# Last stage over four PSUM banks and four u buffers, and a reordered VectorE queue in the first hop

## What was changed

In stage D the tiles rotate over four banks instead of two (`ps_u` and the `ps_sum` pair, which the stage did not use), so a transpose waits for the copy of the tile four back instead of two back. The u rows have four buffers of four tiles instead of two (the two new ones lie over tiles that earlier stages used), and each is loaded up to three groups ahead. The index columns of gathers and scatters are staged for a whole step of eight tiles at the first slot of the step before, instead of four at a time. In stage A VectorE's `copy_u`, the copy of the product of a sum out of `ps_u`, stands ahead of `dense_copy` in every slot instead of behind it.

```diff
-        tailx_idx = [sb(f"tailx_idx{k}", [P, G], i32) for k in range(2)]
+        tailx_idx = [sb(f"tailx_idx{k}", [P, Q], i32) for k in range(2)]
...
-        u_in = [t[:, :].rearrange("p (k d) -> p k d", d=D) for t in keys_bc]
+        u_in = [t.rearrange("p (k d) -> p k d", d=D) for t in
+                (keys_bc[0][:, :], keys_bc[1][:, :], tails_found[:, :, :].rearrange("p q c -> p (q c)"),
+                 listed[:, :, :].rearrange("p t f -> p (t f)")[:, 0:G * D])]
...
+        ps_tail = ps_u + ps_sum
...
-            def load_u(g, half, n=G):
-                until(sp, cy_copied, G * g - G)
+            def load_u(g, part, n=G):
+                until(sp, cy_copied, G * g - 3 * G)
...
             def step_d(d, s, par):
                 store_before(s, par, 0)
                 load_ahead(s, par, 0)
+                store_before(s, par, 1)
                 if not isinstance(d, int) or d > 0:
-                    load_u(2 * d + 1, 1)
-                store_before(s, par, 1)
+                    load_u(2 * d + 3, (2 * par + 3) % 4)
                 load_ahead(s, par, 1)
-                load_u(2 * d + 2, 0)
                 store_before(s, par, 2)
                 load_ahead(s, par, 2)
+                load_u(2 * d + 4, 2 * par)
...
             for k in range(STEP):
                 store_before(STEPS, 1, k)
-            load_u(2 * D_STEPS - 1, 1)
-            load_u(2 * D_STEPS, 0)
...
             def turn_d(n, q, d):
                 pe.wait_ge(tailx_in[q], 16 * d + 16)
-                until(pe, cy_copied, n - 1)
+                until(pe, cy_copied, n - 3)
...
-                    last = pe.transpose(ps_u[q % 2][:, c * P:(c + 1) * P], rows_in[q][:, c * P:(c + 1) * P], ident[:, :])
+                    last = pe.transpose(ps_tail[q % G][:, c * P:(c + 1) * P], rows_in[q][:, c * P:(c + 1) * P], ident[:, :])
...
@@ stage A on VectorE @@
-                    dense_copy(s, q)
                     if not isinstance(a, int) or a > 0 or q >= 3:
                         copy_u(e - 3, (q + 1) % 2, (q - 3) % Q, 16 * (a if q >= 3 else a - 1))
+                    dense_copy(s, q)
...
@@ stage D on VectorE @@
-                    if q % G == 2 and (not isinstance(g, int) or g + 2 <= LAST_GROUP):
+                    if q == 0 and (not isinstance(d, int) or d < D_STEPS):
+                        for k in range(Q):
+                            until(dve, tailx_in[k], 16 * d)
+                        columns(tailx_idx[1 - par][:, :], tail_node, Q * d + Q, Q).then_inc(tailx_staged, 1)
+                    if q == 0 and (not isinstance(d, int) or d > 0):
                         for k in range(G):
-                            dve.wait_ge(tailx_in[G * half + k], 16 * d + 16)
-                        columns(tailx_idx[half][:, :], tail_node, G * g + 2 * G, G).then_inc(tailx_staged, 1)
-                    if q % G == 2 and (not isinstance(g, int) or 2 <= g <= LAST_GROUP + 2):
-                        for k in range(2):
-                            until(dve, scattered[2 * half + k], 32 * (d - 1))
-                        columns(tailo_idx[half][:, :], early_node, G * g - 2 * G, G).then_inc(tailo_staged, 1)
+                            until(dve, scattered[k], 32 * (d - 2))
+                        columns(tailo_idx[1 - par][:, :], early_node, Q * d - Q, Q).then_inc(tailo_staged, 1)
```

More of the change, by code:

```diff
@@ L192, in gnn_program @@
         scatter_idx = [sb(f"scatter_idx{k}", [P, Q], i32) for k in range(2)]
-        tailx_idx = [sb(f"tailx_idx{k}", [P, G], i32) for k in range(2)]
-        tailo_idx = [sb(f"tailo_idx{k}", [P, G], i32) for k in range(2)]
+        tailx_idx = [sb(f"tailx_idx{k}", [P, Q], i32) for k in range(2)]
+        tailo_idx = [sb(f"tailo_idx{k}", [P, Q], i32) for k in range(2)]
         latex_idx = sb("latex_idx", [P, 1], i32)
@@ L315, in gnn_program @@
         tailx_in = sems("tailx_in", Q)
-        u_loaded = sems("u_loaded", 2)
+        u_loaded = sems("u_loaded", 4)
         ta_psum = sem("ta_psum")
@@ L574, in _ @@
             sp.wait_ge(keys2_loaded, 16 * (2 * n_groups - FIRST_GROUPS + B_STEPS + 2))
-            def load_u(g, half, n=G):
-                until(sp, cy_copied, G * g - G)
-                sp.dma_start(u_in[half][:, 0:n, :], tile_rows(u_dram, G * g, n)).then_inc(u_loaded[half], 16)
+            def load_u(g, part, n=G):
+                until(sp, cy_copied, G * g - 3 * G)
+                sp.dma_start(u_in[part][:, 0:n, :], tile_rows(u_dram, G * g, n)).then_inc(u_loaded[part], 16)
             def step_d(d, s, par):
@@ L582, in step_d @@
                 load_ahead(s, par, 0)
+                store_before(s, par, 1)
                 if not isinstance(d, int) or d > 0:
-                    load_u(2 * d + 1, 1)
-                store_before(s, par, 1)
+                    load_u(2 * d + 3, (2 * par + 3) % 4)
                 load_ahead(s, par, 1)
-                load_u(2 * d + 2, 0)
                 store_before(s, par, 2)
                 load_ahead(s, par, 2)
-            load_u(0, 0)
-            load_u(1, 1)
+                load_u(2 * d + 4, 2 * par)
+            for g in range(4):
+                load_u(g, g)
             for d in range(2):
@@ L607, in _ @@
             extra = late_count(sp)
-            load_u(2 * D_STEPS + 1, 1, 1)
+            load_u(2 * D_STEPS + 1, (2 * D_STEPS + 1) % 4, 1)
             with sp.Fori(0, extra + 1) as j:
@@ L795, in _, with gather_d @@
             LAG = 3 * G
-            def gather_d(n, q, group):
-                if q % G == 0:
-                    pool.wait_ge(tailx_staged, group + 1)
+            def gather_d(n, q, d, par):
+                if q == 0:
+                    pool.wait_ge(tailx_staged, d + 1)
                     limit(N)
@@ L803, in gather_d, with scatter_d @@
                 limit(N)
[L804 to L808, removed]
+                gather(rows_in[q][:, :], x[:, :], tailx_idx[par][:, q:q + 1], tailx_in[q])
+            def scatter_d(n, q, d, par):
+                if q == 0:
+                    pool.wait_ge(tailo_staged, d + 1)
                     limit(N)
@@ L811, in scatter_d @@
                 limit(N)
-                scatter(out[:, :], co[q], tailo_idx[q // G][:, q % G:q % G + 1], scattered[q // 2])
+                scatter(out[:, :], co[q], tailo_idx[par][:, q:q + 1], scattered[q // 2])
             def await_stores(turn, par):
@@ L818, in await_stores, with step_d @@
                     limit(N)
-            def step_d(d, turn=None, par=None, gathers=LATE0):
+            def step_d(d, turn, par, gathers=LATE0):
                 for q in range(Q):
@@ L823, in step_d @@
                     if not isinstance(n, int) or n + G < gathers:
-                        gather_d(n + G, (q + G) % Q, 2 * d + q // G + 1)
-                    if q == G and turn is not None:
+                        ahead = q // G
+                        gather_d(n + G, (q + G) % Q, d + ahead, (par + ahead) % 2)
+                    if q == G:
                         await_stores(turn, par)
                     if not isinstance(n, int) or LAG <= n < REAL + LAG:
-                        scatter_d(n - LAG, (q + G) % Q, 2 * d + q // G - 3)
+                        back = 2 - q // G
+                        scatter_d(n - LAG, (q + G) % Q, d - back, (par + back) % 2)
             for k in range(G):
@@ L835, in _ @@
             for k in range(G):
-                gather_d(k, k, 0)
+                gather_d(k, k, 0, 0)
             for d in range(2):
@@ L845, in _ @@
             for k in range(G):
-                gather_d(LATE0 + k, k, 2 * D_STEPS)
+                gather_d(LATE0 + k, k, D_STEPS, D_STEPS % 2)
             for k in range(G):
-                scatter_d(LATE0 - LAG + k, G + k, 2 * D_STEPS - 3)
-            gather_d(LATE0 + G, G, 2 * D_STEPS + 1)
+                scatter_d(LATE0 - LAG + k, G + k, D_STEPS - 2, D_STEPS % 2)
+            gather_d(LATE0 + G, G, D_STEPS, D_STEPS % 2)
             for k in range(RING):
@@ L853, in _ @@
             for k in range(Q):
-                scatter_d(LATE0 - Q + k, k, 2 * D_STEPS - 2 + k // G)
+                scatter_d(LATE0 - Q + k, k, D_STEPS - 1, (D_STEPS - 1) % 2)
             extra = late_count(pool)
@@ L870, in _ @@
             for k in range(REAL - LATE0):
-                scatter_d(LATE0 + k, k, 2 * D_STEPS + k // G)
+                scatter_d(LATE0 + k, k, D_STEPS, D_STEPS % 2)
             scatter_late(extra + 1)
@@ L1058, in _, with copy_ta @@
                 act.wait_ge(v_scattered[k], 16 * n_groups)
-            def copy_ta(n, bank):
+            def copy_ta(n, q):
                 act.wait_ge(ta_psum, n + 1)
                 until(act, cy_psum, n - 1)
-                act.copy(cT[bank][:, :], ps_u[bank][:, 0:D]).then_inc(ta_copied, 1)
+                act.copy(cT[q % 2][:, :], ps_tail[q % G][:, 0:D]).then_inc(ta_copied, 1)
             def c_roots(g, half):
@@ L1081, in step_d @@
                     if not isinstance(n, int) or 0 < n <= REAL:
-                        copy_ta(n - 1, (q + 1) % 2)
```

(39 more changed lines are left out.)

## The program it belongs to

```python
x: (100000, 256) f32;  src, dst: (25000,) int32, dst sorted;  shared_weight: (1024, 256)
def _spmm(edge_src, edge_dst, edge_weight, feats, n_nodes):
    msgs = edge_weight[:, None] * feats[edge_src]
    return jax.ops.segment_sum(msgs, edge_dst, num_segments=n_nodes)
feats = [x]
cur = x
for _ in range(n_blocks - 1):          # three hops
    cur = _spmm(edge_src, edge_dst, edge_weight, cur, n_nodes)
    feats.append(cur)
concat = jnp.concatenate(feats, axis=1)
return _layernorm(x + concat @ shared_weight + output_bias)   # eps 1e-5, last axis
```

## The kernel as it stood

| | value |
|---|---|
| profiled execution | 1837.02 us, span 1834.9 us |
| TensorE (PE) busy over the span | 1607.1 us (88%) |
| VectorE / ScalarE / GpSimd busy | 1167.5 / 1153.2 / 1068.7 us |
| share of the chain that ended last | PE 64%, DVE 14%, issue 9%, DMA 5%, ACT 4% |
| from 1400 to 1700 us (stage D with dense work), each 100 us | PE busy 97.7 to 98.1, granted clock 1.00, DMA share 0.79 to 0.81 |
| from 300 to 600 us (first hop) | PE busy 283.75 of 300, granted clock 1.00, DMA share 0.80 |
| 1778 to 1788, 1788 to 1798, 1798 to 1808 us (the tail), each 10 us | PE busy 2.37, 7.45, 8.46; granted clock 0.62, 0.50, 0.52 |

### Profiler output for the unedited kernel

The page is one execution under the profiler, slowest core; times in us unless marked ns, Lnnn a source line. Parts: engine busy times, 40 slices in busy tenths (PEclk is TensorE's granted clock), DMA queues, the critical chain, the costliest instruction groups (busy, mean ns, idle before and its releaser), DMA issues.

```text
span 1834.9 us, 37575 instructions
## 1 busy us (share of the span) xinstructions
PE 1607.1 (88%) x8468; PEld 1332.1 (73%) x8468; DVE 1167.5 (64%) x4933; ACT 1153.2 (63%) x3038; POOL 1068.7 (58%) x1043
## 2 busy tenths in 40 slices
PE   6899999999999999998788477768999999999973
PEld 5677777777777777787567355547888888888852
DVE  7766666666666676688866312225777777777752
ACT  3677777777777777666467323225777777777762
POOL 2255555555555555304567756655776777777764
PEclk9899999999999999999989799998999999999995
DMA  8987887777878878699579655547887887787751
GB/s 302 393 266 260 265 263 260 259 258 265 262 256 266 262 250 269 218 346 386 163 269 354 209 110 115 107 90 233 267 266 262 271 268 267 266 265 263 235 190 52
DMA packets 214099, 450.85 MB, mean 246 GB/s; under 512 B 30044, under 2 KB 125593, under 8 KB 214022
## 3 DMA queue, kind: packets, MB, share of 16 engines
q1 hardware_dynamic: 164130, 343.20, 53.9%
q0 software_dynamic: 49456, 106.58, 20.8%
q10 hardware_dynamic: 436, 0.20, 0.0%
HBM read 232.78 MB, written 225.74 MB: 250 GB/s over the span
## 4 chain that ended last, share of the span: by engine, by line
PE 64%; DVE 14%; issue 9%; DMA 5%; ACT 4%; POOL 2%; DVEq 1%; ACTq 1%; POOLq 0%; SPq 0%
PE ps_y L1155 26%; PE ps_u L1218 8%; PE ps_u L1363 7%; PE ps_xT L1146 6%; PE ps_sum L1185 6%; PE ps_y L1329 4%; DVE stats L1444 3%; PE ps_u L1212 3%; DVE y_ring L1438 2%; PE ps_u L1357 2%; ACT o_ring L897 1%; DMA entries<-listed_edges,list_idx 1%; DVE mean_var L1453 1%; DMA c_rows<-sums,scatter_idx 1%; PE ps_xT L1322 1%
## 5 line engine op out<-in xcount | busy, mean ns | idle before, releaser
L1155 PE MATMUL ps_y<-w_sb,xT 128*128 128x256 f32 x3128 | 812.6, 386 | 19.2 <-DVE y_ring L1438 19.2
L1155 PEld LDWEIGHTS ps_y<-w_sb,xT 128*128 128x128 f32 x3128 | 565.0, 193 | 81.4 <-issue 20.0
L1438 DVE TENSOR_TENSOR y_ring<-ps_y,bias 128x512 f32<-128x512 f32 x391 | 269.9, 690 | 303.9 <-PE ps_y L1155 303.4
L897 ACT ACTIVATE o_ring<-y_ring,shift,rstd 128x256 f32<-128x256 f32 (+1 forms) x782 | 422.0, 590 | 7.3 <-DMA u_rows<-u_out,scatter_idx 7.3
L884 ACT COPY xT<-ps_xT 128x512 f32<-128x512 f32 x391 | 227.5, 582 | 290.9 <-PE ps_xT L1146 290.0
L656 POOL DMA_INDIRECT tails_found<-tail_keys,table_idx x200 | 201.6, 1008 | 276.4 <-DVE match_out L1607 155.6
L1444 DVE BATCH_NORM_STATS2 stats<-y_ring 128x6 f32<-128x256 f32 (+1 forms) x782 | 291.0, 414 | 3.2
L656 POOL DMA_INDIRECT rows_in<-in_x,tailx_idx x197 | 200.4, 1017 | 107.9 <-issue 39.9
L1146 PE MATMUL ps_xT<-ident,x_ring 128*128 128x128 f32 x1564 | 239.1, 276 | 24.3 <-ACT xT L884 15.4
L1185 PE MATMUL ps_sum<-rows_in,sel 128*128 128x256 f32 x576 | 183.1, 400 | 83.1 <-ACT rows_in L943 45.2
L656 POOL DMA_INDIRECT rows_in<-in_x,gather_idx x200 | 203.8, 1019 | 84.1 <-issue 80.2
(11 more groups left out here) (217 smaller groups left out, 1945.8 us busy)
## 6 DMA issues: line engine op xcount, KB each, us to landing
x_ring<-in_x SPq DMA_DIRECT2D x195, 512.0 KB, 5.7
out_rows<-o_ring SPq DMA_DIRECT2D x195, 512.0 KB, 3.1
c_rows<-zeros SPq DMA_DIRECT2D x50, 512.0 KB, 9.0
c_rows<-sums SPq DMA_DIRECT2D x50, 512.0 KB
u_rows<-u_out SPq DMA_DIRECT2D x50, 512.0 KB, 3.5
keys_bc<-u_rows SPq DMA_DIRECT2D x49, 512.0 KB
keys_bc<-keys_out SPq DMA_DIRECT2D x30, 512.0 KB, 6.7
c_list_rows<-sums SPq DMA_DIRECT2D x11, 512.0 KB
```

The costliest lines, as they stand in the source:

```text
L897: last = act.activation(o_ring[slot][0:rows, r * D:(r + 1) * D], y_ring[k][0:rows, r * D:(r + 1) * D], ACT.Identity, bias=shift[k][0:rows, ...
L1155: last = pe.matmul(ps_y[bank][0:rows, r * D:(r + 1) * D], xT[bank][:, q * P:q * P + rows], w_sb[:, c, :], start=c == 0, stop=c == KC - 1)
L1438: dve.tensor_tensor(y_ring[k][0:rows, half * 2 * D:(half + 1) * 2 * D], ps_y[half][0:rows, :], bias2[0:rows, :], ALU.add).then_inc(y_copie ...
```

## On the chip

Faster: a run takes 4.3% less time than it did.

The changed kernel takes 1756.59 us (median of 8 runs, 1755.5 to 1758.85) against 1836.21 us before (8 runs): a ratio of 0.9569, 95% interval 0.9559 to 0.958, or 79.6 us less. The profiled execution took 1754.18 us, its span is 1752.4 us. From its page: span, busy time by engine, and the chain that ended last.

A forecast was written before the change was run, and what follows sets the result against it. The prediction took TensorE to bound both changed stages and GpSimd the tail. Its terms, 15 (first hop) + 8 (stage D with dense work) + 13 (tail) = 36 us off 1836, gave 1800 us, range 1786 to 1817.

The forecast's parts named there:

- the three places: First hop, 15 us; stage D with dense work, 8 us; tail, 13 us: where the prediction expected time back.
- The step that failed: First hop: the 17.0 us of transpose waits put down to ScalarE's copy of the sum mostly stay.
- the first term: First hop: the 16.3 us of transpose waits for VectorE's copy of the product go; counted as 15 us.
- The second term: Stage D with dense work: four banks remove 6.1 us of waiting, real gaps somewhat longer; counted as 8 us.
- The third term: Tail: earlier loads, earlier indices and four banks remove GpSimd's waits; counted as 13 us.
- The step that GpSimd then bounds the tail: Tail: tiles come faster than GpSimd issues scatters, so GpSimd sets the pace.
- The bound: Tail: GpSimd's three waits, 16.6 us less the usual gaps, are the most it can give.
- The strongest way to the other side: First hop: late product stalls VectorE, delaying ScalarE's copies; hop loses 34 us, time near 1849 us; slower had chance 0.02.

## Review

### Why the prediction was wrong

It forecast 1800 us, 36 us less; the kernel took 1756.59 us, 79.6 us less. The direction and the three places were right, the size was not.

**The main cause of the measured gain** is the swap in the first hop, VectorE's copy of the product of a sum put ahead of its copy of the dense product: alone it took the kernel from 1834.7 to 1789.9 us, 44.8 of the 79.6 us. The hop runs in 25 steps of eight slots, a tile each. In two slots of every eight (3 and 7) the dense product ends last in TensorE's part of the slot; VectorE, in queue order, first waited for it and copied it, and only then copied the product of the sum, for which TensorE's next transpose waits. With the swap in those two slots only the kernel took 1794.8 us.

**The step that failed** was the sentence that 17.0 us of the transposes' waits, put down by the profile to ScalarE's copy of the sum, would mostly stay. They went with the rest: the waits of this row fell from 33.3 to 5.1 us, and none of what is left is put down to ScalarE. The profile names the event that ended last, and in slot 7 that copy, which the transpose doesn't need, happened to end 0.1 us after VectorE's, which it does need. With ScalarE's copy delayed by 0.4 us in every slot the kernel took 1835.8 us, as before, and the profile put all the waits down to VectorE; with VectorE's copy delayed by 0.3 us it took 1856.2 us.

**The size of the first term.** The prediction counted 15 us for the hop, which gave 45.9. Besides the 17.0 us that it left standing, it read the waits of 340 transposes as if they were all: 28.2 us of idle time went there, which is 33.2 us over all 400. The other 12.7 us stand in no idle column, because the disturbed slots cost more than their idle time. At slot 7 of the kernel before the transposes start 1.37 us after the sum's product, and 0.43 us in a slot without a wait; the difference is 0.94 us, and the profile shows 0.77 us of it as idle. Two more slots of the eight were late by 0.16 and 0.06 us and showed no idle time at all. Averaged over the slots from 90 to 720 us, this distance fell from 0.709 to 0.487 us; 0.222 us in 200 slots is 44.4 us, nearly the whole 45.9. With the swap in two slots only it was 0.511 us, which gives 39.6 us, and 39.8 were measured. The Trainium skill, "Perfetto Trace Analysis", section "Identifying Performance Opportunities", says that matmul busy share is no good measure of the distance from the roof and that the share of weight loads is to be used instead, beside the share of the peak rate that is reached. This trace agrees in part: from 200 to 600 us the matmuls done rose by 6.8%; matmul busy rose by only 4.7%, so 2.1 points too little, and weight-load busy by 8.2% (312.97 to 338.73 us), 1.4 points too much.

**The second term, the last stage with dense work,** was counted at 8 us and gave 15.8. The mechanism was right: with the four banks but the old two-deep wait the kernel took 1769.5 us, 12.9 more. The size was off, as idle time was again taken for the cost: the waits read 6.1 us in 415 us, about 7.7 us over the 523 us of the stage, and the prediction added only 2 us for what the modelled ends hide. In the kernel before a wait that shows 0.35 us of idle time (until 1504.68 us) makes the distance from the six dense matmuls to the transposes 1.80 us instead of 1.30, that is 0.50 us longer:

```profile
1500.04 1.46 PE L1155 MATMUL ps_y<-w_sb,xT 128*128 128x256 f32 x6
1501.34 0.38 PE L1357 MATMUL ps_u<-ident,rows_in 128*128 128x128 f32 x2
...
1502.88 1.46 PE L1155 MATMUL ps_y<-w_sb,xT 128*128 128x256 f32 x6
1504.68 0.41 PE L1357 MATMUL ps_u<-ident,rows_in 128*128 128x128 f32 x2 [0.35 <-DVE sums L1922]
```

At that price 7.7 us of idle time are 11.0 us; where the rest of the 15.8 us lies is not shown one by one. The Trainium skill, "Perfetto Trace Analysis", section "Optimizing Tensor Performance", advises to rotate independent groups of matmuls through different PSUM banks so that a copy overlaps the next group; the 12.9 us agree, though here the stage already rotated over two.

**The third term, the tail,** was counted at 13 us and gave 16.6. The step that GpSimd then bounds the tail came true in the main: from some 8 us after the last dense product on, GpSimd issues without a break to the end. The bound, GpSimd's three idle times of 16.6 us less the usual gaps of 0.3 us, so 15.7 us, was not the most that the tail could give, and that the measured 16.6 us are so near to it is in part luck. A new idle time of 4.00 us and one of 0.77 us stand right behind the last dense product, and against them GpSimd had 28 transfers left there and not 31, about 3.8 us less to issue. With only the last two loads of u rows moved ahead of three stores the kernel before took 1828.5 us, 6.1 less.

**The strongest way to the other side** was VectorE held up by a late product, with ScalarE's copies later behind it. It did not come: in the changed kernel VectorE waits for that product (34.9 us from 300 to 600 us), but 57.8 us less for the dense one behind it (89.1 to 31.3 us). The 5.1 us of waits that stayed lie in slot 0 of every second step, where the transpose starts 1.13 us after the sum's product in place of 0.43. The profile puts them down to VectorE's copy of the product, but there the transpose stands 0.05 us behind it and not 0.15 as in the other waits, so this name is in doubt too; what holds TensorE there is open.

### What to carry to other kernels

When an instruction waits for several semaphores, check the named releaser against the program: which tile's event does it need, and does the distance from that event's end to the start repeat (here 0.14 or 0.15 us behind VectorE's copy, in all 49 such waits of the kernel before)? If a wait ends on an engine's in-order queue, ask what that queue itself waits for ahead of it: an operation that is ready belongs ahead of one that isn't. And where TensorE is nearly full, price a wait by the distance between starts in a disturbed and an undisturbed slot, times the slots, and not by its idle time: here that gave 44.4 us for a hop that became 45.9 us shorter, and the idle time 33.2 us.

### What the runs showed that was not expected

A copy of 0.4 us more per slot on ScalarE, 45.4 us from 200 to 600 us at 81% busy in place of 72%, cost nothing (ratio 1.0001), while 0.296 us on VectorE, the engine with the lower share (71% with the addition), cost 23.5 us in the hop. And the idle total hardly changed when ScalarE's copy moved (21.7 and 22.5 us), only its label did.
